# Macaron block on one core: the first norm spread through the weight decode and the first FFN's ticks

## The chip, the cores and the metric

The kernel runs on one NeuronCore of a Trainium2 chip. The metric is the device time of one execution in microseconds (us). Engines are named as in the profile: PE is TensorE's matmul, PEld its weight load, DVE VectorE, ACT ScalarE, POOL GpSimd, SP SyncE, whose queue issues most DMAs.

## What is computed

One macaron block on 2048 tokens of width 256, in float32: half an FFN, a Mamba-2 mixer, half an FFN, each behind a layer norm and added to the residual. The FFN's weights are given as indices into a table of 16 values.

```
x = x + 0.5 * ffn(layernorm(x))     # gate, up: lut[idx] of 688 x 256; down: lut[idx] of 256 x 688
x = x + mamba2(layernorm(x))        # 64 heads of 64, state 128, conv of 4 taps, gated RMS norm
x = x + 0.5 * ffn(layernorm(x))     # the same ffn
ffn(y) = (silu(y @ gate.T) * (y @ up.T)) @ down.T
```

## The kernel before

Each engine has its own program, written out by hand, and semaphores order them. The change lies in the first 135 us: the weight decode and the first ticks of the first FFN. Behind them come the rest of the FFN (24 ticks, and beside them the projections that prepare the mixer), 128 slots of the mixer, and the second FFN.

**Decode.** For each of `gate`, `up` and `down` (in `ORDER`) and each of the 16 table values k, DVE's `pick(i, k)` writes `picked = (idx == k) * lut[k]`, 128x1536, into one of two buffers. PE's `decode(i, k)` adds it, transposed, into three PSUM banks by 12 transposing matmuls; these are 48 steps. Pick s waits until decode s-2 is done (`picked_used`), decode s waits for pick s (`picked_done`). After 16 steps ACT's `weights_hi(i)` rounds the sum to the matmul's reduced float32, and DVE's `weights_lo(i)` keeps the remainder, so that `split_matmul` can multiply in three passes. SP's `spill(i)` then writes both parts to DRAM for the second FFN.

**First norm (`ln1`).** The tokens stand in 16 chunks of 128; four chunks make one of four tiles (T). `vector_stats` (one statistics instruction for each chunk), `vector_variance` (16 aggregates and an addition, for all chunks), ACT's square root, `vector_rstd` (five small chained instructions), `vector_normalise(T)` (four instructions), PE's `tensor_turn(T)` (eight transposes into banks 6 and 7), ACT's `scalar_hi(T)` and DVE's `vector_lo(T)` (two instructions each). All of it stands between the picks and decodes, in blocks: four statistics behind a pick, a whole tile's normalise behind another. A tile's turn waits for the low part of the tile before, since they share banks 6 and 7.

**First FFN.** Tick k is one of 4 tiles times 6 column blocks (`MT`). PE's `ffn_in(k)` makes gate (bank k % 2) and up (bank 2 + k % 2) by 12 matmuls of 512 columns, then `ffn_down(k - 2)` adds into banks 4 and 5. ACT's `ffn_silu`, DVE's `ffn_mult`, ACT's `ffn_hi` and POOL's `ffn_lo` stand between them. ACT and POOL also split the mixer's first weights in the early ticks (`split_x_hi(k)` at ticks 0 to 3), which SP loads into `xw_raw`.

The decode's sums stand in these banks, so tick 0 (banks 0 and 2) waits for the low part of `down`:

```
dec_bank = {"gate": 0, "up": 3, "down": 0}
```

SP's queue issues first the table, then the gate, up and down indices, then the small vectors and the mixer's first weights; ACT's queue issues the four loads of x.

Of the kernel before, what the change touches and what calls it, by code (L numbers as in the profile page):

```python
# [10 lines left out]
F32 = mybir.dt.float32  # L11
# [109 lines left out]
class TileNorm:  # L121
# [55 lines left out]
    def vector_normalise(self, dve, T):  # L177
        if T > 0:
            dve.wait_ge(self.turned, T)
        for s in range(T * CPT, (T + 1) * CPT):  # L180
            self.nc.vector.tensor_scalar(self.xn[:, s % CPT, :], self.x[:, s, :], self.mv[:, s, 0:1],
                                         self.rs[:, s:s + 1], ALU.subtract, ALU.mult).then_inc(self.normed, 1)

    def tensor_turn(self, pe, T, banks=None):
        banks = banks or self.banks
# [15 lines left out]
    def vector_lo(self, dve, T, banks=None):  # L201
        banks = banks or self.banks
        for kt in range(KT):
            dve.wait_ge(self.hi_done, KT * T + kt + 1)
            self.nc.vector.tensor_tensor(self.lo[:, kt, T * TT:(T + 1) * TT], banks[kt],
                                         self.hi[:, kt, T * TT:(T + 1) * TT].bitcast(F32),
                                         ALU.subtract).then_inc(self.lo_done, 1)


def macaron(nc, x, w_in, conv_w, conv_b, dt_bias, a_log, d_param, norm_w, w_out, lut, gate_idx, up_idx, down_idx, out):  # L210
# [179 lines left out]
    halo_in, halo_step, halo_done = sem("halo_in"), sem("halo_step"), sem("halo_done")  # L390
    folded = sem("folded")
    wo_hi_done, wo_lo_done, hid_hi_done, hid_lo_done = [sem(n) for n in ("wo_hi_done", "wo_lo_done", "hid_hi_done", "hid_lo_done")]
    dec_bank = {"gate": 0, "up": 3, "down": 0}
    FFN_TICKS = NT * MT
    AHEAD = 8
    G_TICKS = (4, 7)
# [4 lines left out]
    def dec_psum(n):  # L401

        return psum[:, dec_bank[n]:dec_bank[n] + 3, :].rearrange("p b c -> p (b c)")
# [63 lines left out]
    with nc.Block() as block:  # L467
        @block.sync
        def _(sp):
            sp.dma_start(lut_sb[:], lut.partition_broadcast(P)).then_inc(lut_in, 16)  # L470
            sp.wait_ge(pad_done, 3)
            full = INTER // P
            for n, src in (("gate", gate_idx), ("up", up_idx)):
                sp.dma_start(idx[n][:, 0:full, :],
                             src[0:full * P, :].rearrange("(t p) d -> p t d", p=P)).then_inc(idx_in[n], 16)
                sp.dma_start(idx[n][0:INTER - full * P, full, :], src[full * P:INTER, :]).then_inc(idx_in[n], 16)
            sp.dma_start(idx["down"][:, :, 0:INTER],
                         down_idx.rearrange("(t p) d -> p t d", p=P)).then_inc(idx_in["down"], 16)
            sp.dma_start(w_bc_raw[:], w_in_t[:, :, B_COL:B_COL + 2 * N]).then_inc(w_small_in, 16)
# [31 lines left out]

            def spill(i):
                sp.wait_ge(w_hi_done, i + 1)
                sp.wait_ge(w_lo_done, i + 1)
                for part in ("_hi", "_lo"):
                    sp.dma_start(w_dram[ORDER[i] + part], w[ORDER[i] + part][:].bitcast(F32)).then_inc(spilled, 16)

# [101 lines left out]
        def _(act):  # L619
            def weights_hi(i):  # L620
                act.wait_ge(picked_used, (i + 1) * LUT)
                nc.scalar.activation(w[ORDER[i] + "_hi"][:].rearrange("p a b -> p (a b)"), dec_psum(ORDER[i]),
                                     ACT.Copy).then_inc(w_hi_done, 1)
# [194 lines left out]
                act.wait_ge(rms_var, n + 1)  # L818
                nc.scalar.activation(rms_sd[:, c], rms_ve[:, c], ACT.Sqrt).then_inc(rms_sd_ready, 1)

            for g in range(NT):
                act.dma_start(x_res[:, g * CPT:(g + 1) * CPT, :],
                              x_rows[:, g * CPT:(g + 1) * CPT, :]).then_inc(x_in[g], 16)
            act.wait_ge(vec_in, 32)
            nc.scalar.activation(a_exp[:], a_exp[:], ACT.Exp).then_inc(a_ready, 1)
            ln1.scalar_sqrt(act, 1, 0, NC)
            act.wait_ge(w_small_in, 32)
            act.wait_ge(w_dt_pad, 1)
            nc.scalar.activation(w_bc_hi[:], w_bc_raw[:], ACT.Copy).then_inc(w_small_hi, 1)
            nc.scalar.activation(w_dt_hi[:, :, 0:H], w_dt_raw[:], ACT.Copy).then_inc(w_small_hi, 1)  # L830
            ln1.scalar_hi(act, 0)
            weights_hi(0)
            ln1.scalar_hi(act, 1)
            ln1.scalar_hi(act, 2)
            ln1.scalar_hi(act, 3)
            weights_hi(1)
            weights_hi(2)
            for k in range(FFN_TICKS):
                if k >= 1:
                    ffn_hi(k - 1)  # L840
                ffn_silu(k)
                prep(k)
            ffn_hi(FFN_TICKS - 1)
            act.wait_ge(spilled, 16 * 6)
# [198 lines left out]
        def _(dve):  # L1043
# [8 lines left out]
                nc.vector.tensor_scalar(picked[:, step % 2, :], idx[n][:].rearrange("p a b -> p (a b)"), float(k),  # L1052
                                        lut_sb[:, k:k + 1], ALU.is_equal, ALU.mult).then_inc(picked_done, 1)

            def weights_lo(i):
                n = ORDER[i]
                dve.wait_ge(w_hi_done, i + 1)
                nc.vector.tensor_tensor(w[n + "_lo"][:].rearrange("p a b -> p (a b)"), dec_psum(n),
                                        w[n + "_hi"][:].rearrange("p a b -> p (a b)").bitcast(F32),
                                        ALU.subtract).then_inc(w_lo_done, 1)  # L1060

            def stats1(T):
                dve.wait_ge(x_in[T], 16)
                ln1.vector_stats(T)

            def ffn_mult(k):
                dve.wait_ge(silu_done, k + 1)
# [279 lines left out]
            for i in range(len(ORDER)):  # L1347
                for k in range(LUT):
                    pick(i, k)
                    if i == 0 and k in (3, 5, 7, 9):  # L1350
                        stats1((k - 3) // 2)
                    if (i, k) == (0, 9):
                        ln1.vector_variance(dve, 0, NC)
                    if (i, k) == (0, 11):
                        ln1.vector_rstd(dve, 1, 0, NC)
                        ln1.vector_normalise(dve, 0)
                    if (i, k) == (0, 14):
                        ln1.vector_normalise(dve, 1)
                    if (i, k) == (0, 15):
                        ln1.vector_lo(dve, 0)  # L1360
                    if (i, k) == (1, 1):
                        weights_lo(0)
                    if (i, k) == (1, 3):
                        ln1.vector_lo(dve, 1)
                        ln1.vector_normalise(dve, 2)
                    if (i, k) == (1, 7):
                        ln1.vector_lo(dve, 2)
                        ln1.vector_normalise(dve, 3)
                    if (i, k) == (1, 11):
                        ln1.vector_lo(dve, 3)  # L1370
                    if (i, k) == (2, 1):
                        weights_lo(1)
            weights_lo(2)
            for k in range(FFN_TICKS):
                if k % MT == 2 and k > MT:
                    ffn_add(k // MT - 1)
                ffn_mult(k)
                prep(k)
            dve.wait_ge(chan_in, 80)

# [55 lines left out]
        def _(pe):  # L1436
            def decode(i, k):

                n = ORDER[i]
                if n == "down" and k == 0:  # L1440
                    pe.wait_ge(w_lo_done, 1)
                rows, cols = idx[n].shape[1], idx[n].shape[2] // P
                step = i * LUT + k
                pe.wait_ge(picked_done, step + 1)
                for c in range(cols):
                    for r in range(rows):
                        block_at = c * rows + r
                        src = picked[:, step % 2, (r * cols + c) * P:(r * cols + c + 1) * P]
                        last = nc.tensor.matmul(dec_psum(n)[:, block_at * P:(block_at + 1) * P], src, ident[:],
                                                start=(k == 0 and block_at % 4 == 0), stop=(k == LUT - 1),  # L1450
                                                is_transpose=True, skip_group_check=True)
                last.then_inc(picked_used, 1)

            def turn1(T):
                if T > 0:
                    pe.wait_ge(ln1.lo_done, KT * T)
                ln1.tensor_turn(pe, T)

            def ffn_in(k):
                T, m = divmod(k, MT)  # L1460
                if k == 0:
                    pe.wait_ge(w_lo_done, 3)
                if m == 0:
                    pe.wait_ge(ln1.lo_done, KT * (T + 1))
                for what, b, done, free in (("gate", k % 2, gate_done, silu_done), ("up", 2 + k % 2, up_done, h_done)):
# [76 lines left out]
            def prep(k):  # L1542
# [32 lines left out]
                if k == 23:  # L1575
                    turn_cum(0)
                if k == 24:
                    pe.wait_ge(w_lo_done, 3)
                    proj_bc(2, (2, 3))
                if k == 25:  # L1580
                    pe.wait_ge(cumT_done, 2 * BATCH)
# [131 lines left out]
            for i in range(len(ORDER)):  # L1713
                for k in range(LUT):
                    decode(i, k)
                    if (i, k) == (0, 13):
                        turn1(0)
                    if (i, k) == (1, 1):
                        turn1(1)
                    if (i, k) == (1, 5):  # L1720
                        turn1(2)
                    if (i, k) == (1, 9):
                        turn1(3)
            for k in range(FFN_TICKS):
                ffn_in(k)
                if k >= 2:
                    ffn_down(k - 2)
                prep(k)
# [76 lines left out]
```

## Time and profile before

| | |
|---|---|
| median of 3 runs (lowest, highest) | 1440.45 us (1440.12, 1440.48) |
| the profiled execution: its time, its span | 1438.42 us, 1436.7 us |
| busy in the span: PE, DVE, ACT, POOL | 92%, 82%, 70%, 59% |
| mean granted clock of TensorE | 0.977 |

The shares are means over stages with different limits, so they say nothing on the stage that is changed; that stage is read by itself, in windows and timelines. The profiled execution is 2.03 us below the median of the runs.

### The profile page before, as it was taken

How to read it: one execution, taken by the hardware profiler on the slowest of the kernel's cores; microseconds unless marked ns; L12 is line 12 of the kernel's file. 1: busy time of each engine (PE TensorE's matmuls, PEld its weight loads, DVE VectorE, ACT ScalarE, POOL GpSimd, SP SyncE). 2: the span in 40 equal slices, each digit the busy share in tenths (PEclk: the TensorE clock that was granted, in tenths of full speed). 3: DMA queues.
4: the chain of work that ended last, by engine and by line, in shares of the span. 5: the costliest groups of instructions: out<-in, count | busy, mean ns of one | idle time of the engine just before them, and what ended most of it. 6: DMA issues, size and time to landing. Idle time of an engine off the chain costs nothing.

```text
span 1436.7 us, 26981 instructions
## 1 busy us (share of the span) xinstructions
PE 1320.8 (92%) x8896; PEld 1127.6 (78%) x8896; DVE 1184.9 (82%) x2643; ACT 1001.2 (70%) x2043; POOL 846.8 (59%) x920
## 2 busy tenths in 40 slices
PE   5889886757999999999999999999999999998998
PEld 4788775645888888888888888888888888876887
DVE  5862534575999999999999999999999999997542
ACT  1114434566889888878988888898888889883432
POOL 1005211004678787977878787787878778765322
PEclk9999998988999999999999999999999999998999
DMA  6221000223454355444365454444545534345000
GB/s 131 67 89 37 16 1 15 67 60 78 113 123 106 97 126 119 119 121 114 102 112 129 112 123 119 107 105 123 123 114 119 115 100 119 110 109 201 16 16 30
DMA packets 102090, 136.49 MB, mean 95 GB/s; under 512 B 27744, under 2 KB 49856, under 8 KB 101824
## 3 DMA queue, kind: packets, MB, share of 16 engines
q1 hardware_dynamic: 99840, 132.67, 36.7%
q10 hardware_dynamic: 2112, 2.10, 0.4%
q8 instruction: 73, 1.20, 0.3%
q14 instruction: 65, 0.53, 0.1%
HBM read 124.76 MB, written 9.96 MB: 94 GB/s over the span
## 4 chain that ended last, share of the span: by engine, by line
PE 45%; DVE 25%; issue 11%; ACT 3%; DVEq 0%; POOLq 0%; POOL 0%; ACTq 0%
PE psum L38 10%; PE psum L40 9%; PE psum L39 9%; PE psum L1667 6%; DVE xs L1219 5%; PE psum L1656 4%; DVE inner L1270 4%; PE psum L1644 3%; DVE M L1246 3%; DVE psum L1278 3%; DVE xend L1236 3%; DVE mixed L1300 2%; PE psum L1633 2%; DVE carry L1270 1%; DVE xdt L1229 1%
## 5 line engine op out<-in xcount | busy, mean ns | idle before, releaser
L797 ACT ACTIVATE M<-cum_row,cum_table 128x128 f32<-128x128 f32 x1024 | 312.0, 390 | 0.0
L1219 DVE SCALAR_TENSOR_TENSOR xs<-psum,conv_w_sb,xs 128x509 f32<-128x509 f32 (+2 forms) x384 | 282.9, 737 | 0.4
L958 POOL TENSOR_TENSOR hid_lo<-hid,hid_hi 128x512 fp32r<-128x512 f32 x128 | 206.9, 1616 | 71.4 <-PE psum L40 65.4
L1004 POOL TENSOR_TENSOR hid<-hid,sg 128x512 f32<-128x512 f32 x128 | 165.7, 1294 | 91.8 <-DVE hid L1287 91.7
L990 POOL TENSOR_TENSOR squares<-squares,sq 128x512 f32<-128x512 f32 x124 | 160.2, 1292 | 66.6 <-ACT sq L774 66.6
L1246 DVE TENSOR_TENSOR M<-M,CB 128x1024 f32<-128x1024 f32 x128 | 184.5, 1442 | 0.0
L1667 PE MATMUL psum<-M,xdt 128*64 128x128 f32 x2048 | 140.8, 279 | 18.8 <-DVE psum L1278 18.7
L1667 PEld LDWEIGHTS psum<-M,xdt 128*64 128x64 f32 x2048 | 110.7, 137 | 41.4 <-DVE M L1246 22.9
L779 ACT ACTIVATE sg<-psum 128x512 f32<-128x512 f32 x128 | 75.1, 587 | 96.8 <-PE psum L40 89.2
L811 ACT ACTIVATE xs<-psum,conv_b_sb,conv_w_sb 128x512 f32<-128x512 f32 x128 | 99.1, 775 | 60.8 <-PE psum L40 60.1
L1644 PE MATMUL psum<-xend,B_tok 128*128 128x128 f32 x1024 | 138.7, 279 | 2.0 <-DVE carry L1270 1.1
L909 POOL TENSOR_TENSOR ffn_hidden_lo<-ffn_hidden,ffn_hidden_hi 128x512 fp32r<-128x512 f32 x24 | 30.8, 1282 | 178.9 <-ACT ffn_hidden_hi L629 178.9
L805 ACT ACTIVATE M<-M 128x1024 f32<-128x1024 f32 x128 | 134.5, 1051 | 0.5
L1644 PEld LDWEIGHTS psum<-xend,B_tok 128*128 128x128 f32 x1024 | 126.2, 194 | 6.6 <-issue 4.5
L1270 DVE SCALAR_TENSOR_TENSOR inner<-inner,decay_table,psum 128x64 f32<-128x64 f32 x512 | 117.5, 269 | 0.0
L38 PE MATMUL psum<-xT_hi,gw_hi 128*128 128x512 f32 x256 | 114.6, 447 | 2.2 <-DVE x_res L1077 1.5
L38 PE MATMUL psum<-hid_hi,wo_hi 128*128 128x512 f32 x256 | 101.8, 398 | 11.6 <-ACT eT L708 8.6
L955 POOL CAST hid_hi<-hid 128x512 fp32r<-128x512 f32 x128 | 103.7, 810 | 12.5 <-DVE ez L1143 4.3
L1656 PE MATMUL psum<-CT,inner 128*128 128x128 f32 x768 | 106.7, 275 | 0.9 <-DVE inner L1270 0.9
L1278 DVE TENSOR_TENSOR psum<-psum,e_row 128x512 f32<-128x512 f32 (+1 forms) x128 | 84.2, 658 | 28.4 <-PE psum L1656 27.7
L1656 PEld LDWEIGHTS psum<-CT,inner 128*128 128x128 f32 x768 | 98.5, 192 | 3.9 <-DVE inner L1270 1.4
L40 PE MATMUL psum<-xT_hi,gw_lo 128*128 128x512 f32 x256 | 101.5, 396 | 0.0
(197 smaller groups left out, 3420.2 us busy)
## 6 DMA issues: line engine op xcount, KB each, us to landing
cum_row<-cum_scratch SPq DMA_DIRECT2D x256, 256.0 KB, 4.4
e_row<-e_scratch SPq DMA_DIRECT2D x256, 128.0 KB, 3.3
xw_raw<-L_attn_in_proj_w_dram SPq DMA_DIRECT2D x32, 128.0 KB, 4.8
wo_raw<-L_attn_out_proj_w_dram SPq DMA_DIRECT2D x32, 128.0 KB, 4.5
gw_raw<-L_attn_in_proj_w_dram SPq DMA_DIRECT2D x16, 256.0 KB, 5.6
x_res<-_attn_hidden_states_dram ACTq DMA_DIRECT2D x4, 512.0 KB, 9.2
x_scratch<-x_res SPq DMA_DIRECT2D x4, 512.0 KB, 2.6
x_res<-x_scratch SPq DMA_DIRECT2D x1, 2048.0 KB, 9.2
```

Source lines behind the costliest of these rows:

```text
L38: nc.tensor.matmul(out, l_hi, r_hi, start=start, stop=False, skip_group_check=skip)
L40: return nc.tensor.matmul(out, l_lo, r_hi, start=False, stop=stop, skip_group_check=skip)
L797: last = nc.scalar.activation(M[:, v % 3, h, c * CH:(c + 1) * CH], cum_row[:, v % 2, h, c * CH:(c + 1) * CH], ACT.Relu, bias=scalar_of(CUM ...
L958: nc.gpsimd.tensor_tensor(hid_lo[:], hid[:, v % 2, :], hid_hi[:, v % 2, :].bitcast(F32), ALU.subtract).then_inc(hid_lo_done, 1)
L990: nc.gpsimd.tensor_tensor(squares[:, tile(t)], squares[:, tile(t)], sq[:], ALU.add).then_inc(squares_done, 1)
L1004: nc.gpsimd.tensor_tensor(hid[:, v % 2, :], hid[:, v % 2, :], sg[:, v % 8, :], ALU.mult).then_inc(hid_done, 1)
L1219: nc.vector.scalar_tensor_tensor(xs[:, v % 7, shift:], psum[:, X_BANK + v % 2, 0:TT - shift], tap_of(v, step), xs[:, v % 7, shift:], ALU.m ...
L1246: nc.vector.tensor_tensor(M[:, v % 3], M[:, v % 3], cb, ALU.mult).then_inc(M_done, 1)
L1270: nc.vector.scalar_tensor_tensor(after, before, scalar_of(CHUNK_DECAY, v, chunk, h), psum[:, ST_BANK, c * P + h * HP:c * P + (h + 1) * HP] ...
L1644: last = nc.tensor.matmul(psum[:, ST_BANK, c * P:(c + 1) * P], B_tok[:, t * CPT + c, :], xend[:, c].rearrange("p h q -> p (h q)"), start=T ...
L1656: last = nc.tensor.matmul(psum[:, Y_BANK, c * CH:(c + 1) * CH], before.rearrange("p h q -> p (h q)"), CT[:, tok:tok + CH], start=(c == fir ...
L1667: last = nc.tensor.matmul(psum[h * HP:(h + 1) * HP, Y_BANK, c * CH:(c + 1) * CH], xdt[:, v % 2, c, h, :], M[:, v % 3, h, c * CH:(c + 1) * CH],
```

## The change

Three things move. (1) SP loads the gate indices first, then the table, then x (which ACT's queue loaded before), then the rest as before. (2) Behind a pick stands at most one short instruction: one statistics instruction, one normalise of a chunk, or a third (512 columns) of a weight's low part. The exceptions are the variance behind pick (1, 3) and the reciprocal root behind pick (1, 5). Only tile 0 is turned during the decode; tiles 1 to 3 are normalised, turned and split in ticks 0 to 5. (3) The decode's banks change: gate 3 to 5, up 0 to 2, down 3 to 5. Tick 0 now waits for the low parts of gate and up alone, tick 1 for that of `down`.

```diff
-    dec_bank = {"gate": 0, "up": 3, "down": 0}
+    dec_bank = {"gate": 3, "up": 0, "down": 3}
...
-            sp.dma_start(lut_sb[:], lut.partition_broadcast(P)).then_inc(lut_in, 16)
-            sp.wait_ge(pad_done, 3)
...
+            load_idx("gate", gate_idx)
+            sp.dma_start(lut_sb[:], lut.partition_broadcast(P)).then_inc(lut_in, 16)
+            for g in range(NT):
+                sp.dma_start(x_res[:, g * CPT:(g + 1) * CPT, :],
+                             x_rows[:, g * CPT:(g + 1) * CPT, :]).then_inc(x_in[g], 16)
+            load_idx("up", up_idx)
...
+            weights_hi(0)
+            ln1.scalar_sqrt(act, 1, 0, NC)
             ln1.scalar_hi(act, 0)
-            weights_hi(0)
-            ln1.scalar_hi(act, 1)
-            ln1.scalar_hi(act, 2)
-            ln1.scalar_hi(act, 3)
...
                 ffn_silu(k)
+                if k in (1, 3, 5):
+                    ln1.scalar_hi(act, (k + 1) // 2)
...
+                    if i == 0 and k >= 3:
+                        stats1(k - 3)
+                    if i == 1 and k < 3:
+                        stats1(k + 13)
+                    if (i, k) == (1, 3):
                         ln1.vector_variance(dve, 0, NC)
-                    if (i, k) == (0, 11):
+                    if (i, k) == (1, 5):
                         ln1.vector_rstd(dve, 1, 0, NC)
...
+                    if i == 1 and 6 <= k < 6 + CPT:
+                        ln1.normalise_of(k - 6)
+                    if i == 1 and 10 <= k < 13:
+                        weights_lo(0, k - 10)
+                    if i == 1 and 13 <= k < 13 + KT:
+                        ln1.lo_of(dve, 0, k - 13)
+                    if i == 2 and k in (2, 4, 6):
+                        weights_lo(1, k // 2 - 1)
+            for third in range(3):
+                weights_lo(2, third)
...
                 ffn_mult(k)
+                if k in (0, 2, 4):
+                    ln1.vector_normalise(dve, k // 2 + 1)
+                if k in (1, 3, 5):
+                    ln1.vector_lo(dve, (k + 1) // 2)
...
-                if k == 0:
-                    pe.wait_ge(w_lo_done, 3)
+                if k < 2:
+                    pe.wait_ge(w_lo_done, (6, 9)[k])
...
+                    if (i, k) == (1, 11):
+                        ln1.tensor_turn(pe, 0)
             for k in range(FFN_TICKS):
                 ffn_in(k)
+                if k in (1, 3, 5):
+                    turn1((k + 1) // 2)
```

The built program shows where the instructions stand. On SP's queue, at its start, before:

```order
L470 DMA lut_sb<-L_ffn_lut_dram 128x16
L474 DMA gate_idx_sb<-L_ffn_gate_idx_dram 128x5x256
L476 DMA gate_idx_sb<-L_ffn_gate_idx_dram 48x256
L474 DMA up_idx_sb<-L_ffn_up_idx_dram 128x5x256
L476 DMA up_idx_sb<-L_ffn_up_idx_dram 48x256
```

And now:

```order
L480 DMA gate_idx_sb<-L_ffn_gate_idx_dram 128x5x256
L483 DMA gate_idx_sb<-L_ffn_gate_idx_dram 48x256
L486 DMA lut_sb<-L_ffn_lut_dram 128x16
L488 DMA x_res<-L_attn_hidden_states_dram 128x4x256 x4
L480 DMA up_idx_sb<-L_ffn_up_idx_dram 128x5x256
```

The gate's two loads moved ahead of the table, and x's four stand ahead of the up indices. On DVE, in the up decode, before (`gate_lo` is a weight's low part, `xT_lo` the low part of a turned tile, `xn` a normalised chunk):

```order
L1052 TENSOR_SCALAR picked<-up_idx_sb,lut_sb 128x1536 x2
L1058 TENSOR_TENSOR gate_lo<-psum,gate_hi 128x1536
L1052 TENSOR_SCALAR picked<-up_idx_sb,lut_sb 128x1536 x2
L205 TENSOR_TENSOR xT_lo<-psum,xT_hi 128x512 x2
L181 TENSOR_SCALAR xn<-x_res,ln_mv,ln_rstd 128x256 x4
L1052 TENSOR_SCALAR picked<-up_idx_sb,lut_sb 128x1536 x4
```

And now:

```order
L1062 TENSOR_SCALAR picked<-up_idx_sb,lut_sb 128x1536
L184 TENSOR_SCALAR xn<-x_res,ln_mv,ln_rstd 128x256
L1062 TENSOR_SCALAR picked<-up_idx_sb,lut_sb 128x1536
L1069 TENSOR_TENSOR gate_lo<-psum,gate_hi 128x512
L1062 TENSOR_SCALAR picked<-up_idx_sb,lut_sb 128x1536
```

The blocks of several instructions between picks became one instruction behind each. On PE, from the first decode to the first FFN matmul, before (`xn` is a tile's turn):

```order
L1449 MATMUL psum<-ident,picked 128x128 x168
L190 MATMUL psum<-ident,xn 128x128 x8
L1449 MATMUL psum<-ident,picked 128x128 x48
L190 MATMUL psum<-ident,xn 128x128 x8
L1449 MATMUL psum<-ident,picked 128x128 x48
L190 MATMUL psum<-ident,xn 128x128 x8
L1449 MATMUL psum<-ident,picked 128x128 x48
L190 MATMUL psum<-ident,xn 128x128 x8
L1449 MATMUL psum<-ident,picked 128x128 x264
L38 MATMUL psum<-xT_hi,gate_hi 128x512
```

And now, with the place between ticks 1 and 2 behind the dots:

```order
L1459 MATMUL psum<-ident,picked 128x128 x336
L193 MATMUL psum<-ident,xn 128x128 x8
L1459 MATMUL psum<-ident,picked 128x128 x240
L38 MATMUL psum<-xT_hi,gate_hi 128x512
...
L40 MATMUL psum<-xT_hi,up_lo 128x512
L193 MATMUL psum<-ident,xn 128x128 x8
L38 MATMUL psum<-xT_hi,gate_hi 128x512
```

Three of the four turns left the decode; the first of them now stands behind tick 1.

## Rows read from the trace of the kernel before

**Rows 1.** Windows: window, length, each engine's busy time, granted clock, DMA share, GB/s

```profile
37.50:41.20 3.70, 3.67 (x19) 3.67 (x20) 1.92 (x2) 0.00 (x0) 0.00 (x0) 0.55 0.05 0
101.85:106.30 4.45, 4.45 (x13) 3.54 (x14) 0.00 (x0) 0.90 (x2) 0.00 (x0) 0.62 0.84 352
260.00:1300.00 1040.00, 988.25 (x6863) 835.67 (x6863) 988.68 (x2241) 877.76 (x1852) 757.61 (x835) 0.99 0.45 110
```

**Rows 2.** Waits in 0 to 110 us: total, times, longest

```profile
PE psum L1449 <- DVE picked L1052: 25.0, 11, 13.2
```

**Rows 3.** DMA in 0 to 30 us: rate in 40 slices; issues, KB, us to landing

```profile
GB/s 0 0 2 14 103 249 298 341 370 385 385 388 381 384 389 384 385 409 377 380 336 128 59 40 10 2 2 5 6 7 4 4 5 10 2 0 0 0 0 0
...
x_res<-_attn_hidden_states_dram ACTq DMA_DIRECT2D x4, 512.0 KB, 9.2
...
gate_idx_sb<-L_ffn_gate_idx_dram SPq DMA_DIRECT2D x1, 640.0 KB, 8.3
...
xw_raw<-L_attn_in_proj_w_dram SPq DMA_DIRECT2D x1, 128.0 KB, 38.3
...
gate_idx_sb<-L_ffn_gate_idx_dram SPq DMA_DIRECT2D x1, 48.0 KB, 9.9
...
lut_sb<-L_ffn_lut_dram SPq DMA_DIRECT2D x1, 8.0 KB, 4.7
```

**Rows 4.** Timeline of SP's queue, 0 to 40 us: start, us of issuing, DMA

```profile
0.81 0.39 SPq L470 DMA_DIRECT2D lut_sb<-L_ffn_lut_dram  x1
1.55 0.38 SPq L474 DMA_DIRECT2D gate_idx_sb<-L_ffn_gate_idx_dram  x1
...
29.37 21.94 SPq L498 DMA_DIRECT2D xw_raw<-L_attn_in_proj_w_dram  x1
```

**Rows 5.** Timeline of DVE, 0 to 140 us: start, us, instruction, idle before

```profile
11.99 1.95 DVE L1052 TENSOR_SCALAR picked<-gate_idx_sb,lut_sb 128x1536 f32<-128x1536 int32 x2 [11.99 <-DMA gate_idx_sb<-L_ffn_gate_idx_dram]
...
18.98 1.40 DVE L149 BATCH_NORM_STATS2 ln_stats<-x_res 128x6 f32<-128x256 f32 x4
...
29.91 1.17 DVE L159 BATCH_NORM_AGGREGATE ln_mv<-ln_stats 128x2 f32<-128x6 f32 x16
...
31.20 1.94 DVE L1052 TENSOR_SCALAR picked<-gate_idx_sb,lut_sb 128x1536 f32<-128x1536 int32 x2
33.05 0.24 DVE L171 RECIPROCAL ln_rstd<-ln_sd 128x16 f32<-128x16 f32 x1
...
35.17 1.38 DVE L181 TENSOR_SCALAR xn<-x_res,ln_mv,ln_rstd 128x256 f32<-128x256 f32 x4
...
45.18 1.28 DVE L205 TENSOR_TENSOR xT_lo<-psum,xT_hi 128x512 fp32r<-128x512 f32 x2
...
84.03 1.02 DVE L1052 TENSOR_SCALAR picked<-down_idx_sb,lut_sb 128x1536 f32<-128x1536 int32 x1 [0.32 <-PE psum L1449]
...
100.04 1.76 DVE L1058 TENSOR_TENSOR down_lo<-psum,down_hi 128x1536 fp32r<-128x1536 f32 x1 [3.10 <-ACT down_hi L622]
```

**Rows 6.** Timeline of PE, 0 to 140 us

```profile
13.15 7.50 PE L1449 MATMUL psum<-ident,picked 128*128 128x128 f32 x48 [13.15 <-DVE picked L1052]
...
41.87 1.04 PE L190 MATMUL psum<-ident,xn 128*128 128x128 f32 x8
42.74 1.47 PE L1449 MATMUL psum<-ident,picked 128*128 128x128 f32 x12
...
79.81 18.71 PE L1449 MATMUL psum<-ident,picked 128*128 128x128 f32 x168 [1.50 <-DVE picked L1052]
101.85 0.50 PE L38 MATMUL psum<-xT_hi,gate_hi 128*128 128x512 f32 x1 [3.33 <-DVE down_lo L1058]
...
106.30 0.39 PE L38 MATMUL psum<-xT_hi,gate_hi 128*128 128x512 f32 x1
...
109.09 0.39 PE L38 MATMUL psum<-xT_hi,gate_hi 128*128 128x512 f32 x1
```

**Rows 7.** Timeline of ACT, 0 to 140 us

```profile
112.17 0.42 ACT L641 ACTIVATE xw_hi<-xw_raw 128x256 fp32r<-128x256 f32 x1 [0.88 <-DMA xw_raw<-L_attn_in_proj_w_dram]
```

More of the change, by code:

```diff
@@ L180, in vector_normalise, with normalise_of @@
         for s in range(T * CPT, (T + 1) * CPT):
-            self.nc.vector.tensor_scalar(self.xn[:, s % CPT, :], self.x[:, s, :], self.mv[:, s, 0:1],
-                                         self.rs[:, s:s + 1], ALU.subtract, ALU.mult).then_inc(self.normed, 1)
+            self.normalise_of(s)
+    def normalise_of(self, s):
+        self.nc.vector.tensor_scalar(self.xn[:, s % CPT, :], self.x[:, s, :], self.mv[:, s, 0:1],
+                                     self.rs[:, s:s + 1], ALU.subtract, ALU.mult).then_inc(self.normed, 1)
     def tensor_turn(self, pe, T, banks=None):
@@ L203, in vector_lo, with lo_of @@
         for kt in range(KT):
[L204 to L207, printed above, removed]
+            self.lo_of(dve, T, kt, banks)
+    def lo_of(self, dve, T, kt, banks=None):
+        banks = banks or self.banks
+        dve.wait_ge(self.hi_done, KT * T + kt + 1)
+        self.nc.vector.tensor_tensor(self.lo[:, kt, T * TT:(T + 1) * TT], banks[kt],
+                                     self.hi[:, kt, T * TT:(T + 1) * TT].bitcast(F32),
+                                     ALU.subtract).then_inc(self.lo_done, 1)
 def macaron(nc, x, w_in, conv_w, conv_b, dt_bias, a_log, d_param, norm_w, w_out, lut, gate_idx, up_idx, down_idx, out):
@@ L469, in _, with load_idx @@
         def _(sp):
-            sp.dma_start(lut_sb[:], lut.partition_broadcast(P)).then_inc(lut_in, 16)
-            sp.wait_ge(pad_done, 3)
             full = INTER // P
-            for n, src in (("gate", gate_idx), ("up", up_idx)):
+            def load_idx(n, src):
                 sp.dma_start(idx[n][:, 0:full, :],
                              src[0:full * P, :].rearrange("(t p) d -> p t d", p=P)).then_inc(idx_in[n], 16)
+                sp.wait_ge(pad_done, 3)
                 sp.dma_start(idx[n][0:INTER - full * P, full, :], src[full * P:INTER, :]).then_inc(idx_in[n], 16)
+            load_idx("gate", gate_idx)
[4 more added lines that the diff above has]
+            load_idx("up", up_idx)
             sp.dma_start(idx["down"][:, :, 0:INTER],
@@ L513, in spill @@
                 sp.wait_ge(w_hi_done, i + 1)
-                sp.wait_ge(w_lo_done, i + 1)
+                sp.wait_ge(w_lo_done, 3 * (i + 1))
                 for part in ("_hi", "_lo"):
@@ L819, in rms_sqrt @@
                 nc.scalar.activation(rms_sd[:, c], rms_ve[:, c], ACT.Sqrt).then_inc(rms_sd_ready, 1)
-            for g in range(NT):
-                act.dma_start(x_res[:, g * CPT:(g + 1) * CPT, :],
-                              x_rows[:, g * CPT:(g + 1) * CPT, :]).then_inc(x_in[g], 16)
             act.wait_ge(vec_in, 32)
             nc.scalar.activation(a_exp[:], a_exp[:], ACT.Exp).then_inc(a_ready, 1)
-            ln1.scalar_sqrt(act, 1, 0, NC)
             act.wait_ge(w_small_in, 32)
@@ L1053, in pick, with weights_lo, stats1 @@
                                         lut_sb[:, k:k + 1], ALU.is_equal, ALU.mult).then_inc(picked_done, 1)
-            def weights_lo(i):
+            def weights_lo(i, third):
                 n = ORDER[i]
                 dve.wait_ge(w_hi_done, i + 1)
-                nc.vector.tensor_tensor(w[n + "_lo"][:].rearrange("p a b -> p (a b)"), dec_psum(n),
-                                        w[n + "_hi"][:].rearrange("p a b -> p (a b)").bitcast(F32),
+                c = slice(third * TT, (third + 1) * TT)
+                nc.vector.tensor_tensor(w[n + "_lo"][:].rearrange("p a b -> p (a b)")[:, c], dec_psum(n)[:, c],
+                                        w[n + "_hi"][:].rearrange("p a b -> p (a b)").bitcast(F32)[:, c],
                                         ALU.subtract).then_inc(w_lo_done, 1)
-            def stats1(T):
-                dve.wait_ge(x_in[T], 16)
-                ln1.vector_stats(T)
+            def stats1(s):
+                if s % CPT == 0:
+                    dve.wait_ge(x_in[s // CPT], 16)
+                ln1.stats_of(s)
             def ffn_mult(k):
@@ L1349, in _ @@
                     pick(i, k)
-                    if i == 0 and k in (3, 5, 7, 9):
-                        stats1((k - 3) // 2)
-                    if (i, k) == (0, 9):
+                    if i == 0 and k >= 3:
[3 more added lines that the diff above has]
+                    if (i, k) == (1, 3):
                         ln1.vector_variance(dve, 0, NC)
-                    if (i, k) == (0, 11):
+                    if (i, k) == (1, 5):
                         ln1.vector_rstd(dve, 1, 0, NC)
[L1356 to L1373, printed above, removed]
+                    if i == 1 and 6 <= k < 6 + CPT:
[8 more added lines that the diff above has]
+                weights_lo(2, third)
             for k in range(FFN_TICKS):
@@ L1440, in decode @@
                 if n == "down" and k == 0:
-                    pe.wait_ge(w_lo_done, 1)
+                    pe.wait_ge(w_lo_done, 3)
                 rows, cols = idx[n].shape[1], idx[n].shape[2] // P
@@ L1454, in turn1 @@
             def turn1(T):
-                if T > 0:
-                    pe.wait_ge(ln1.lo_done, KT * T)
+                pe.wait_ge(ln1.lo_done, KT * T)
                 ln1.tensor_turn(pe, T)
@@ L1577, in prep @@
                 if k == 24:
-                    pe.wait_ge(w_lo_done, 3)
                     proj_bc(2, (2, 3))
@@ L1715, in _ @@
                     decode(i, k)
[L1716 to L1723, printed above, removed]
+                    if (i, k) == (1, 11):
+                        ln1.tensor_turn(pe, 0)
             for k in range(FFN_TICKS):
                 ffn_in(k)
+                if k in (1, 3, 5):
+                    turn1((k + 1) // 2)
                 if k >= 2:
```

## The prediction

> **What bounds the kernel now.** The windows come first. From 260 to 1300 us, the mixer, DVE is busy 988.68 of 1040 us [rows 1]. Nothing there is touched, so whatever the front of the program gains or loses should pass through as a shift. The front itself is read from the timelines of PE and DVE. PE transposes from 13.15 us, and its last decode ends at 79.81 + 18.71 = 98.52 us; tick 0 starts at 101.85 and tick 1 at 106.30 [rows 6].
>
> What limits the decode differs along the way. At its end, with nothing but picks on DVE, PE runs 14 steps (x168) in 18.71 us without a gap, 1.336 us a step [rows 6], and DVE idles 0.32 us before each pick, waiting for PE [rows 5]. There PE is the bound. Earlier PE waits for picks: 25.0 us in 11 waits, of which 13.2 is the start [rows 2], so 11.8 us inside the decode. These waits follow the blocks of norm work on DVE. A pick may run only two steps ahead, so a block longer than DVE's spare time stops PE, and PE can't win it back.
>
> DVE's spare time per step is the key number. Two picks in a row last 1.95 us (at 11.99) and one 1.02 (at 84.03) [rows 5], so picks can follow each other every 0.93 us. 1.336 - 0.93 leaves 0.40 us behind each pick in which DVE works for nothing.
>
> **The change part by part.**
>
> *The start.* The first pick starts at 11.99 us and waits for the gate indices [rows 5]. Their large load is issued at 1.55 and lands 8.3 us later, at 9.85; the small one about 2.0 us behind it [rows 3, 4]. Meanwhile x's four loads (512 KB each, landing in 9.2 us at the median) move on ACT's queue [rows 3]. After the change the large load is issued where the table was, at 0.81 [rows 4], and nothing runs beside it. The rate's ramp, in slices of 0.75 us [rows 3], carries 2 + 14 + 103 + 249 + 298 = 666 GB/s times 0.75 us = 500 KB by 5.25 us, and the remaining 155 KB of 655 at 341 GB/s take 0.5 more: 5.7 us. With the 2.0 us of the small load behind it the gate is there at 7.7; the table, issued at about 2.1, lands 4.7 us later [rows 3], at 6.8. I take 7.5 us for the first pick, a gain of **4.5**. The bounds: without the lag of the small load 6.0; with the old transfer time of 8.3 and the lag, 0.81 + 10.3 = 11.1, a gain of 0.9. x's first tile is needed only behind pick 3, over 6 us after the first pick, and the up indices after 16 steps, both later than the 15.75 us by which the rate falls.
>
> The Trainium skill (DMA: Bandwidth & Descriptors, Queues, rings and completion order) says that an engine round-robins between the queues that have work, so x on ACT's queue took turns with the gate. By that page's fit (Anatomy of one DMA: 2.0 us and bytes over 436 GB/s) the gate alone would take an estimated 3.5 us and be there at 4.3, and the sum below would come out some 2 us lower. No row here shows a load that early.
>
> *The decode, first pick to last transpose.* Before: 98.52 - 11.99 = 86.5 us. After, in terms:
> - 48 steps at 1.336: 64.1.
> - First pick to first matmul: 13.15 - 11.99 = 1.2 [rows 5, 6].
> - The slow first steps: x48, four steps, take 7.50 us against 5.34 [rows 6]; 2.2 more.
> - One turn, 41.87 to 42.74: 0.87 [rows 6].
> - Sixteen statistics at 1.40 / 4 = 0.35 and four normalises at 1.38 / 4 = 0.345 [rows 5]: each under 0.40, covered by PE's step. Nothing; if the cover is not there, 5.6 + 1.4 = 7.0.
> - Low parts of 512 columns: 1.28 / 2 = 0.64 each [rows 5], 0.24 over the cover. Eight stand behind picks; the first of tile 0 falls in the turn. Seven times 0.24: 1.7 (uncovered, 2.8 more).
> - The variance block, 29.91 to 31.20: 1.29 - 0.40 = 0.9. The root's chain, 33.05 to 35.17: 2.12 - 0.40 = 1.7 [rows 5].
>
> Together 72.6, a gain of **13.9**. Two of the old blocks of stall stay, variance and root, but each alone. Before, the low clock followed on two such stalls (0.55 from 37.5 to 41.2 us [rows 1]); if it came back it would cost 3.70 x 0.45 = 1.7. ACT's order is no cost: the root's input is written after pick (1, 3), long after `weights_hi(0)` could start.
>
> *The handover.* Before, from the decode's end to tick 1: 106.30 - 98.52 = 7.8 us, because tick 0 waits 3.33 us for `down`'s low part and then needs 4.45 us at a granted clock of 0.62 (mostly the lower of its two levels, 1.2 GHz), against 109.09 - 106.30 = 2.79 for tick 1 [rows 1, 6]. After, tick 0 starts at once, and tick 1 waits for the same two steps: 3.33, and 0.16 because three pieces of 0.64 replace one of 1.76 [rows 5]. 3.5 us, a gain of **4.3**. Tick 0 hides in this wait if it runs at the upper level; at the low one tick 1 starts 1.0 us later.
>
> *The turns in the ticks.* Three turns at 0.87 come back on PE, which has no gap there: **2.6** lost. Normalise and split run on DVE and ACT, which are idle for most of a tick. The normalise of tile 1 follows tick 0's product, while tick 1 is on PE; its turn comes after tick 1, so I price this wait at nothing. What is queued behind a late turn is PE's next tick.
>
> *SP's spill and the mixer's weights.* ACT waited 0.88 us for the third `xw_raw`, until 112.17 [rows 7], 10.3 us after `down_lo`. Put at the same distance it lands at 7.5 + 72.6 + 3.5 + 10.3 = 93.9 and now holds up ACT's next high parts. PE needs them after tick 4, which ends no earlier than 83.6 + 4 x 2.79 + 2 x 0.87 = 96.5, the down projections left out. Nothing, with 2.6 us to spare; at most 1.5 lost.
>
> **Sum:** -4.5 - 13.9 - 4.3 + 2.6 = **-20.1 us**. The profiled execution's 1438.42 becomes 1418.3; the median stands 2.03 above it, so I forecast **1420** (1440.45 - 20.1 = 1420.35).
>
> **The rivals.**
>
> *The inserts are not covered.* If the loop from decode to pick to decode has no slack, each insert delays the next transposes by its full length: 7.0 + 2.8 = 9.8 us more, 1430. For it: the cover is only 0.05 wider than a statistics instruction. Against: DVE's 0.32 us of idling [rows 5] lies exactly where they go. VectorE: DVE Perf Modes (Terms) of the Trainium skill says that the pipe drains after every instruction, which speaks for this rival; the picks here start 0.93 us apart though one lasts 1.02, so the trace shows no pause.
>
> *The gate arrives at the old pace.* Then the start gains 0.9 and the time is 1424. For it: SP alone feeds the queue now. Against: while x's loads land one after another, the rate stays between 370 and 409 GB/s up to 15 us [rows 3].
>
> *More comes of it.* The gate at 6.0 and half of the stalls absorbed by the pick that is ahead: 1.5 + 2.1 more, 1416.5.
>
> *Slower: SP's queue.* x's loads now stand ahead of everything else on SP, whose queue is already stuck: the first `xw_raw` is 21.94 us in issuing and lands 38.3 us after 29.37, at 67.7 [rows 3, 4]. ACT splits it in tick 0, at about 84 us, and ACT's in-order program holds the FFN's high parts until then. Every us past about 88 is a us lost; it decides the sign at 108, a landing 40 us later than before, and at 112 the time would be 1444. Against: the bytes are the same, and x's whole 12 us would only bring 80.
>
> **How the numbers follow.** Forecast 0.65, inserts uncovered 0.10, old pace 0.11, more 0.10, slower by the queue 0.04. From 1414.5 to 1427 the range holds the forecast with its bounds (clock, 1.7 and 1.0; `xw_raw`, 1.5), old pace and most of "more"; it leaves out the uncovered inserts in full and the queue. The kernel's measurement can tell about 0.2%, 2.9 us, from no change; only the queue rival reaches that side, split between same and slower: faster 0.96, same 0.02, slower 0.02.
>
> **What would show it.** First pick near 7.5 us; transposes in the gate decode at 1.34 us a step with the statistics between picks; two gaps on PE of 0.9 and 1.7 in the up decode; last decode near 80, tick 1 near 83.6, and no gap in ticks 2 to 6 beyond the turns; then a constant shift. A late `xw_raw`, PE waiting for picks throughout the gate decode, or a turn that waits for `xn` would make it wrong.

## The result and the profile after

| | before | after |
|---|---|---|
| median (lowest, highest) of 5 runs each | 1440.48 us (1440.12, 1442.92) | 1433.27 us (1430.92, 1435.32) |
| ratio, 95% interval | | 0.9944 [0.9929, 0.9959] |
| the profiled execution: its time, its span | 1438.42 us, 1436.7 us | 1430.92 us, 1429.2 us |
| mean granted clock of TensorE | 0.977 | 0.975 |

The change gains 7.2 us, not 20. The forecast of 1420 is missed and so is its range, by 6 us. The 12.9 us that are missing are less than one gap on PE. One run of experiment 9 (1506.33 us at a granted clock of 0.833) fell into a slow state of the chip and is left out of its numbers.

PE's timeline after the change, beside [rows 6] (start, duration, instruction, count, idle time before with its releaser):

```profile
21.92 16.13 PE L1459 MATMUL psum<-ident,picked 128*128 128x128 f32 x144 [0.42 <-DVE picked L1062]
38.73 11.32 PE L1459 MATMUL psum<-ident,picked 128*128 128x128 f32 x96 [0.68 <-DVE picked L1062]
49.89 1.04 PE L193 MATMUL psum<-ident,xn 128*128 128x128 f32 x8
50.77 0.93 PE L1459 MATMUL psum<-ident,picked 128*128 128x128 f32 x7
67.39 28.39 PE L1459 MATMUL psum<-ident,picked 128*128 128x128 f32 x233 [15.69 <-issue]
...
99.24 0.50 PE L38 MATMUL psum<-xT_hi,gate_hi 128*128 128x512 f32 x1 [0.69 <-DVE down_lo L1069]
...
102.12 1.04 PE L193 MATMUL psum<-ident,xn 128*128 128x128 f32 x8
...
125.84 0.39 PE L38 MATMUL psum<-xT_hi,gate_hi 128*128 128x512 f32 x1
```

Behind the turn of tile 0, in step (1, 12), PE makes seven of twelve transposes and then nothing for 15.69 us. No engine is named as the releaser: "issue" is a wait for nothing that the profile shows. Behind it 233 transposes run to 95.78 without a stop. Tick 1 starts at 99.24 and tick 7 at 125.84.

PE's waits of the kernel after (total, times, longest), beside [rows 2]:

```profile
PE psum L1459 <- issue: 15.7, 1, 15.7
...
PE psum L1459 <- DVE picked L1062: 9.3, 3, 8.2
```

The eleven waits for picks, 25.0 us, have become three, and 8.2 of their 9.3 us is the start. What the change was to remove is gone; one wait of another kind stands in its place.

The windows after, cut at these places (window, length, PE busy with its count, granted clock, DMA share, GB/s):

```profile
51.70:67.39 15.69, 0.00 (x1) 0.59 0.25 75
67.39:71.00 3.61, 3.61 (x17) 0.50 0.80 330
71.00:95.78 24.78, 24.78 (x219) 0.99 0.16 66
95.78:99.24 3.46, 2.77 (x12) 1.00 0.00 0
99.24:125.84 26.60, 26.60 (x157) 1.00 0.23 80
```

The gap costs more than its length. The granted clock falls inside it, to a mean of 0.59, and stands at 0.50, the lower of its two levels, for the first 3.61 us of work behind it.

DVE's timeline after, beside [rows 5]:

```profile
7.02 1.95 DVE L1062 TENSOR_SCALAR picked<-gate_idx_sb,lut_sb 128x1536 f32<-128x1536 int32 x2 [7.02 <-DMA lut_sb<-L_ffn_lut_dram]
...
20.23 1.64 DVE L1062 TENSOR_SCALAR picked<-gate_idx_sb,lut_sb 128x1536 f32<-128x1536 int32 x1
...
23.49 1.02 DVE L1062 TENSOR_SCALAR picked<-gate_idx_sb,lut_sb 128x1536 f32<-128x1536 int32 x1
24.43 0.42 DVE L153 BATCH_NORM_STATS2 ln_stats<-x_res 128x6 f32<-128x256 f32 x1
24.80 1.02 DVE L1062 TENSOR_SCALAR picked<-gate_idx_sb,lut_sb 128x1536 f32<-128x1536 int32 x1
...
39.52 0.24 DVE L171 RECIPROCAL ln_rstd<-ln_sd 128x16 f32<-128x16 f32 x1
...
40.63 1.02 DVE L1062 TENSOR_SCALAR picked<-up_idx_sb,lut_sb 128x1536 f32<-128x1536 int32 x1
```

The first pick starts 4.97 us earlier, and the table is now what comes last. With a statistics instruction between them two picks start 24.80 - 23.49 = 1.31 us apart: PE's step is kept.

The DMA view after, 0 to 14 us, beside [rows 3] (KB, us to landing):

```profile
gate_idx_sb<-L_ffn_gate_idx_dram SPq DMA_DIRECT2D x1, 640.0 KB, 4.4
...
gate_idx_sb<-L_ffn_gate_idx_dram SPq DMA_DIRECT2D x1, 48.0 KB, 4.2
...
lut_sb<-L_ffn_lut_dram SPq DMA_DIRECT2D x1, 8.0 KB, 5.0
```

SP's queue after, beside [rows 4] (start, us of issuing):

```profile
21.88 6.95 SPq L505 DMA_DIRECT2D d_sb<-L_attn_D_param_dram  x2
28.87 26.09 SPq L512 DMA_DIRECT2D xw_raw<-L_attn_in_proj_w_dram  x2
```

What was under way on the DMA side while PE stood? First the DMA view of 23 to 64.5 us (packets, MB, share of 16 engines for each queue):

```profile
DMA packets 8176, 0.17 MB, mean 4 GB/s; under 512 B 7956, under 2 KB 8176, under 8 KB 8176
## 3 DMA queue, kind: packets, MB, share of 16 engines
q1 hardware_dynamic: 8176, 0.17, 10.6%
```

Then the same view of 64.5 to 66.6 us:

```profile
q1 hardware_dynamic: 797, 0.68, 98.1%
q8 instruction: 1, 0.02, 2.9%
q14 instruction: 1, 0.01, 0.9%
```

And the same row of the views of 23 to 26 us and of 26 to 62 us:

```profile
q1 hardware_dynamic: 3910, 0.02, 73.0%
q1 hardware_dynamic: 3834, 0.02, 4.7%
```

In the first 3 us about half of the 8176 packets pass; by its landing (18.78 + 7.4 = 26.2 us) most of them are the 4096 pieces of `norm_sb`, 4 bytes each. Then, for 36 us, nothing moves but 3834 tiny packets, about 106 in a us: the two loads of `d_sb`, 64 partitions of 32 elements of 4 bytes, with a stride of two in the source, so 4096 pieces. Not one packet of the kind "instruction" is among them. Near 64 us they end. Then one packet on q14 (at 64.6) and one on q8 (16 KB of instructions, at 65.2) come through, and 2.2 us later PE goes on.

That the packets on q8 are PE's is an inference: the whole trace has 73 of them and 17,792 matmuls and weight loads of PE, 244 to a packet; and in all seven traces with the short loads each wait of this kind in the decode ends 2.2 to 2.4 us behind one of them.

The kernel before met the same place. PE's timeline of before, rows that I had not read as a hint:

```profile
66.95 0.71 PE L1449 MATMUL psum<-ident,picked 128*128 128x128 f32 x5
67.95 10.37 PE L1449 MATMUL psum<-ident,picked 128*128 128x128 f32 x91 [0.28 <-issue]
```

The trace records 349 transposes ahead of this wait in the kernel before and 351 ahead of the gap after. Before, PE got there at 67.7 us and waited 0.28 us; after the change it gets there at 51.7. One row of the kernel before doesn't fit a full stop: in its DMA view of 23 to 64.5 us one q8 packet comes through (at 33.2 us), in the middle of the same two loads:

```profile
q8 instruction: 1, 0.02, 0.1%
```

**Theory.** The next portion of PE's instructions arrives at an absolute time, 67 us, set by the two `d_sb` loads: its request is not served while their short descriptors drain. **Rivals.** The decode is limited by something in its new order (a pick, a bank, a semaphore that the trace doesn't name); or SP's stuck queue is to blame; or the gap has a fixed length behind a place in the program.

### The profile page after: what moved, and what is told of

It is laid out like the page before. It is cut to its first block, busy times and chain, and to the rows that moved or that the text cites. A ratio compares the mean times of both kernels' runs of the same rounds, so it can differ in the third digit from the quotient of the medians.

```text
span 1429.2 us, 26987 instructions
## 1 busy us (share of the span) xinstructions
PE 1316.4 (92%) x8896; PEld 1125.0 (79%) x8896; DVE 1188.7 (83%) x2649; ACT 1000.6 (70%) x2043; POOL 847.6 (59%) x920
## 4 chain that ended last, share of the span: by engine, by line
PE 45%; DVE 23%; issue 11%; ACT 3%; POOL 2%; DVEq 0%; POOLq 0%; ACTq 0%
PE psum L38 11%; PE psum L40 9%; PE psum L39 9%; DVE xs L1231 5%; PE psum L1675 5%; PE psum L1664 4%; DVE inner L1282 4%; PE psum L1652 3%; DVE M L1258 3%; DVE xend L1248 2%; DVE psum L1290 2%; DVE mixed L1312 2%; PE psum L1641 2%; DVE carry L1282 1%; DVE xdt L1241 1%
```

## The experiments

**1. The loads made whole: `after_d`.** The changed kernel with `d_param` loaded once, contiguous, and spread by two POOL copies; the values in `d_sb` are the same.

```diff
-                d_pairs = d_param.rearrange("(k two) -> two k", two=2)
-                for half in range(2):
-                    sp.dma_start(d_sb[half * HP:(half + 1) * HP, :], d_pairs[half].partition_broadcast(HP)).then_inc(chan_in, 16)
+                sp.dma_start(d_all[:], d_param.partition_broadcast(P)).then_inc(d_in, 16)
...
+            for half in range(2):
+                rows = slice(half * HP, (half + 1) * HP)
+                nc.gpsimd.tensor_copy(d_sb[rows, :], d_all[rows].rearrange("p (k two) -> p two k", two=2)[:, half]).then_inc(d_done, 1)
```

> The changed kernel, but D_param is loaded once as 64 values a partition (128 long descriptors in place of 4096 of 4 bytes) and spread to d_sb by two POOL copies. Theory (PE's instruction fetch is held until the two d_sb loads have drained): the 15.7 us gap on PE in the up decode goes, the decode ends near 80 us, the time is 1417.6 us (1415 to 1420). Rival (PE's fetch is late by its own place in the program, whatever the loads do): the gap stays and the time is 1433 us.

Measured: 1416.5 us (1414.89 to 1417.87) against 1439.9, ratio 0.9836 [0.9817, 0.9855]. PE's timeline and waits of this kernel:

```profile
50.77 27.18 PE L1466 MATMUL psum<-ident,picked 128*128 128x128 f32 x240
```

```profile
PE psum L1466 <- DVE picked L1068: 9.1, 3, 8.0
```

Its SP queue, and its DMA view of 23 to 64.5 us:

```profile
21.54 3.12 SPq L505 DMA_DIRECT2D d_all<-L_attn_D_param_dram  x1
24.70 0.95 SPq L512 DMA_DIRECT2D xw_raw<-L_attn_in_proj_w_dram  x2
```

```profile
q1 hardware_dynamic: 5525, 2.41, 21.7%
q8 instruction: 2, 0.03, 0.3%
q14 instruction: 1, 0.01, 0.1%
```

The gap is gone: 240 transposes in one piece, where the kernel after has 7, a hole and 233. The instruction packets now come inside this window; narrower windows of the same view put q8's at 35.1 and 49.7 us, ahead of PE, and q14's at 36.9, between them. Nothing in the order of the decode is to blame. The decode ends at 77.95, tick 1 starts at 81.42 and tick 7 at 108.01, where the kernel after has 125.84.

**2. The same edit in the kernel before: `before_d`.**

> The kernel before with the same replacement of the d_sb loads. Theory: PE reaches the same place at 67.7 us and waits 0.28 us there, so the time stays within 1.5 us of 1440.5. Against the theory would be a gain of several us: then the loads cost the kernel before something else.

Measured: 1440.02 us (1435.99 to 1441.65) against 1439.9, ratio 1.0 [0.999, 1.0009]. The "issue" wait is gone here too:

```profile
67.35 2.78 PE L1456 MATMUL psum<-ident,picked 128*128 128x128 f32 x24
```

So the loads cost the kernel before nothing that can be measured. Their price of 16.8 us (1433.27 - 1416.5; 15.6 by the two ratios) appears only when PE comes early.

**3. The loads on another queue: `after_d_act`.** The changed kernel with the two loads moved from SP's queue to ACT's.

```diff
-                    sp.dma_start(d_sb[half * HP:(half + 1) * HP, :], d_pairs[half].partition_broadcast(HP)).then_inc(chan_in, 16)
+                    act.dma_start(d_sb[half * HP:(half + 1) * HP, :], d_pairs[half].partition_broadcast(HP)).then_inc(chan_in, 16)
```

> The changed kernel with the two d_sb loads on ACT's queue in place of SP's. If the DMA engine that drains them is what holds the fetch: the gap stays within some us of 15.7, 1431 to 1435 us. If a stuck SP queue is what holds it: the gap goes, about 1418 us. In both cases xw_raw should land tens of us earlier where only the queue was in its way.

Measured, one run: 1428.58 us. PE's timeline, SP's queue, and a row of the DMA view of 23 to 64.5 us:

```profile
61.97 8.20 PE L1460 MATMUL psum<-ident,picked 128*128 128x128 f32 x46 [10.71 <-issue]
```

```profile
28.93 32.87 SPq L509 DMA_DIRECT2D xw_raw<-L_attn_in_proj_w_dram  x2
```

```profile
norm_sb<-L_attn_norm_w_dram SPq DMA_DIRECT2D x1, 16.0 KB, 41.7
```

The gap stays at its place, 5 us shorter; the short packets, issued 4 to 6 us earlier than on SP's queue, end near 60 us here, and the q8 packet comes at 59.6. So the loads need not stand in SP's queue to hold up PE. The run does not clear that queue, though: it is stuck here too, 32.87 us in issuing `xw_raw` against 26.09 above. `norm_sb`, on SP's queue, lands 41.7 us after its issue in place of 7.4, with no load of `d_sb` on its queue: the loads hold up another queue's transfers as well as instructions. `xw_raw` landed at 63.1 us in place of 67.4, not tens of us earlier, and the time is lower than I had put down.

**4. The loads cut in quarters: `after_d_split`.** As many short descriptors, at the same place in SP's queue, in eight loads of 512. The theory that it tests came from experiment 5, which was run first.

```diff
-                    sp.dma_start(d_sb[half * HP:(half + 1) * HP, :], d_pairs[half].partition_broadcast(HP)).then_inc(chan_in, 16)
+                    for c in range(4):
+                        sp.dma_start(d_sb[half * HP:(half + 1) * HP, 8 * c:8 * c + 8],
+                                     d_pairs[half, 8 * c:8 * c + 8].partition_broadcast(HP)).then_inc(chan_in, 16)
```

> The changed kernel with each of the two d_sb loads cut into four of 512 short descriptors, so that the same 4096 descriptors stay in the same place of SP's queue. Theory, mended by the doubled loads (a fetch asked for while such a load drains is served at the end of that one load, not of all of them): PE's gap shrinks to at most 5 us, the time is 1418 to 1423 us. Rival (the fetch waits until all of the short descriptors are through, 66 us): the gap stays near 15.7, 1433 us.

Measured, one run: 1420.26 us.

```profile
53.00 17.25 PE L1461 MATMUL psum<-ident,picked 128*128 128x128 f32 x137 [2.84 <-issue]
```

The short packets drain until about 62 us, yet the q8 packet comes at 50.7. So it isn't the sum of the short descriptors that counts: with smaller loads the wait is shorter. Whether that goes by the size of one load or by how many stand ahead of the request isn't shown.

**5. The loads doubled: `after_d_twice`.** The two loads are issued a second time, into a buffer that nothing reads.

> The changed kernel with the two d_sb loads issued a second time into a tile that nothing reads, behind the first. Theory: the drain takes 39 us longer, PE's gap grows from 15.7 to about 55 us at the same instruction, the time is about 1472 us. Rival (fetch late by its own place): gap 15.7 us, 1433 us. The mixer's first weights wait behind the same loads, so tick 0 would be late as well where PE's gap does not hide it.

Measured, one run: 1443.31 us.

```profile
67.88 17.55 PE L1464 MATMUL psum<-ident,picked 128*128 128x128 f32 x127 [16.60 <-issue]
92.40 14.34 PE L1464 MATMUL psum<-ident,picked 128*128 128x128 f32 x106 [6.97 <-issue]
```

```profile
68.03 24.01 SPq L516 DMA_DIRECT2D xw_raw<-L_attn_in_proj_w_dram  x2
```

Neither forecast held, a gap of 55 us or an unchanged time. The first gap ends at 67.88, as without the second pair, though the short packets now go on until about 103 us. A second gap stands 127 transposes later (254 instructions with their weight loads), and ends at 92.40, while short packets are still under way. So a request doesn't wait for all the short loads; which of them it waits for, and by what mechanism, stays open (below). SP's queue, issuing `xw_raw` until 92.04, is stuck for 24 us beyond the first gap's end, and in the kernel after it had issued `xw_raw` at 54.96, 12 us before PE went on. So a stuck SP queue by itself isn't what PE waits for.

**6. The old start in the changed kernel: `after_old_start`.** The gap still there; the table first and x on ACT's queue again, as in the kernel before.

> The changed kernel, its two short-descriptor loads as they are, with the old start (table first, x on ACT's queue, first pick near 11.5 us). If PE's next instructions come at an absolute time set by the loads, the 4.9 us that the start gives in the repaired kernel are worth nothing here: the first half of the decode comes 4 to 5 us later, the gap on PE shrinks from 15.7 to about 11 us and still ends at 66 to 68, and the time is that of the changed kernel, 1433 (1430.5 to 1435). Rival: the gap is a fixed length behind a place in the program; then it stays 15.7, ends near 72, and the time is 1437 to 1439.

Measured: 1434.81 us (1432.03 to 1436.45), ratio to before 0.9965 [0.9951, 0.9978], against 0.9944 for the kernel after: 0.2%, with intervals that overlap. DVE's and PE's timelines:

```profile
11.23 1.95 DVE L1062 TENSOR_SCALAR picked<-gate_idx_sb,lut_sb 128x1536 f32<-128x1536 int32 x2 [11.23 <-DMA gate_idx_sb<-L_ffn_gate_idx_dram]
```

```profile
53.99 0.93 PE L1459 MATMUL psum<-ident,picked 128*128 128x128 f32 x7
68.68 3.68 PE L1459 MATMUL psum<-ident,picked 128*128 128x128 f32 x16 [13.76 <-issue]
```

The first pick is 4.2 us later than in the kernel after, PE reaches the gap 3.2 us later, and tick 7 (127.57) is only 1.7 us later. The gap gives way, to 13.76 us and not to the 11 that I had put down: a fixed length would have ended at 70.6. That it ends 1.3 us later than in the kernel after, where I had expected no delay, goes with the loads: here the last `d_sb` load leaves SP at 30.08, 1.2 us later than the 28.87 above. The same holds in all five traces with these two loads whole on SP's queue: it has issued them at 28.87 to 30.08 us, and PE ends its first wait 38.4 to 38.6 us after that.

**7. The old banks in the changed kernel: `after_old_banks`.** The handover as before, behind the gap.

```diff
-    dec_bank = {"gate": 3, "up": 0, "down": 3}
+    dec_bank = {"gate": 0, "up": 3, "down": 0}
...
-                if k < 2:
-                    pe.wait_ge(w_lo_done, (6, 9)[k])
+                if k == 0:
+                    pe.wait_ge(w_lo_done, 9)
```

> The changed kernel, its loads as they are, with the old banks (gate 0 to 2, up 3 to 5, down 0 to 2) and tick 0 waiting for all low parts of down. The handover lies behind the gap, so what the banks give is kept whole: 4.5 us slower than the changed kernel, 1437.8 (1436 to 1440), with the same gap of 15 to 16 us at the same place. Rival: a gap of 11 us or less, or no loss from the banks, would say that the place or the length hangs on something else than the loads.

Measured: 1439.28 us (1435.82 to 1442.1), ratio 0.9996 [0.9986, 1.0005].

```profile
67.90 4.35 PE L1459 MATMUL psum<-ident,picked 128*128 128x128 f32 x24 [16.98 <-issue]
```

Tick 1 starts at 104.54, 5.3 us later than in the kernel after, and the time is 6.0 us longer, more than the 4.5 that I had put down. The gap is longer than expected (PE gets there 0.8 us earlier) and ends 0.5 us later, with the loads. What is won behind the gap is kept in full; of what is won ahead of it (experiment 6), tick 7 keeps 1.7 of 4.2 us, about 1.2 of them because the loads themselves are issued earlier.

**8 and 9. Two terms of the sum, without the gap.** `after_d` with the old start, and `after_d` with the old banks (the edits of 6 and 7).

> after_d with the start alone undone: the table first, then the gate indices, x on ACT's queue. The start's term, as measured between the two traces (first pick 11.99 before, 7.0 after): 4.5 to 5.2 us slower than after_d, 1421 to 1422. Rival (the start is hidden by a later wait, for the fetch or for the mixer's weights): the same as after_d, 1416.5.

> after_d with the old banks and the old wait of tick 0 for down's low part. Theory (the handover's term, 4.3 us): tick 1 starts 7.8 us after the decode's end in place of 3.5, with tick 0 partly at the low clock; 4.3 us slower than after_d, 1420 to 1421. Rival (only the work of tick 0 at the full clock moves): 2.8 us slower, 1419.

Measured, against 1438.98 of before: old start 1419.96 us, ratio 0.9870 [0.9853, 0.9886]; old banks 1420.09 us (three runs), ratio 0.9867 [0.985, 0.9883]; `after_d` has 0.9836 [0.9817, 0.9855]. By the ratios the start is worth 0.34%, 4.9 us, and the handover 0.31%, 4.5 us. Both differences have the sign and about the size that was forecast, but the intervals touch, and the medians alone give 3.5 and 3.6 us. In the trace of the old start, tick 7 begins at 111.25, 3.2 us later than in `after_d`, though the first pick is 4.3 us later.

## Why the prediction was wrong

**The step that failed** is the decode's term, "48 steps at 1.336". It lets PE run from first to last transpose with its next instruction always at hand. They were not at hand: 15.69 us at step (1, 12), and 2.0 us behind it at the low clock (233 transposes took 28.39 us; at the pace of `after_d`, 27.18 / 240 each, they take 26.4). That is 17.7 us; taking the loads away gave back 16.8. So the decode took 88.76 us, from 7.02 to 95.78, in place of 72.6.

I had seen the cause and priced it in the wrong place. The fourth rival, "Slower: SP's queue", which called that queue "already stuck", looked at who waits for the late `xw_raw`, and rightly found no one of weight. It didn't ask what else is held up while the same short packets drain. The hint was the wait of 0.28 us for "issue" in the kernel before. A short wait looks like a small cost, but it says that the two sides met at 67.9 us, and that whoever comes earlier will stand. The change brings PE there 16.0 us earlier (67.67 - 51.70), and 15.69 of them were lost.

**What held**, point by point:
- *Start*, forecast 4.5: 4.97 at the first pick, and 3.2 to 4.9 of the time in experiment 8. The gate's large load landed at 0.81 + 4.4 = 5.2 us, between my 5.7 and the estimate of 4.3 from the Trainium skill (DMA: Bandwidth & Descriptors, Anatomy of one DMA), whose fit is given there for DMAs that GpSimd issues, while SP issues this one. The small load landed at 5.8, 0.5 behind it and not 2.0, and the table, at 1.96 + 5.0 = 6.96, now sets the first pick. So the prediction's "some 2 us lower" for a gate at 4.3 was wrong too: its own 6.8 for the table left 0.7.
- *Decode without the gap*, forecast 72.6 from first pick to last transpose: 88.76 - 15.69 = 73.1, and 71.2 in `after_d`. The statistics were covered; the rival "inserts not covered" falls with the picks 1.31 us apart. Of the two forecast waits, the variance's 0.9 was 0.68, and the root's 1.7 did not come: its chain took 40.63 - 39.52 = 1.11 us, not 2.12, and left no wait on PE. PE's third wait, 0.42 at 21.92 in the gate decode, was not forecast; the pick before it took 1.64 us in place of 1.02.
- *Handover*, forecast 3.5 from the decode's end to tick 1: 3.46, and 3.6 to 4.5 us gained in experiment 9 (forecast 4.3). Tick 0 was hidden, at full clock.
- *Turns in the ticks*, forecast 2.6 lost: tick 1 to tick 7 took 26.60 us against 130.21 - 106.30 = 23.91, 2.7 more. No turn waited.
- *The sum*, -20.1: without the short loads tick 7 starts at 108.01, 22.2 us earlier than before, and the median is 1416.5, inside the range.

**What is not settled.** Tick 7 comes only 4.4 us earlier after the change, while the median gains 7.2. The stretch from tick 7 to the mixer's first convolution has the same instructions, but took 129.87 us before, 126.93 after and 131.34 in `after_d`, at granted clocks of 0.93, 0.96 and 0.92. PE has pauses there, and these three executions differ by up to 4.4 us in it; what decides it was not tried.

## What to carry to other kernels

A short wait for nothing that the profile shows, on an engine that is about to be made faster, can be an arrival time and not a cost: look at which DMA ends just then. Before pulling a stage forward, look for transfers made of thousands of tiny pieces that stay in flight beside it for tens of us, even when nobody waits for their data; load contiguously and rearrange on an idle engine. Time won ahead of such a point is worth little unless it also brings the transfer forward, and time won behind it all of it, so ask of each term of a sum on which side it lies.

## What the runs showed of the hardware

PE's instructions come by DMA, in packets of 16 KB (by the inference above), and such a packet can be held for tens of us by small loads of the kernel. Two loads of 2048 pieces of 4 bytes held PE's next packet until 65.2 us on SP's queue and until 59.6 on ACT's; eight loads of 512 only until 50.7. Without them a packet came at 35.1. If that is the one that came at 65.2 in the kernel after (in both traces the packet ahead of it came between 22.4 and 22.6), the loads held it for an estimated 30 us, of which PE felt 15.69. Not every packet is held so long: in the kernel before one came through at 33.2, while the same loads drained.

The Trainium skill (DMA: Bandwidth & Descriptors, Queues, rings and completion order) says that a DMA engine takes turns between the queues that have work, at the end of each packet of at most 64 descriptors. At 106 pieces in a us, a turn of 64 would be an estimated 0.6 us. The gaps of 15.69 and 2.84 us differ from that by far, so whatever holds the request is not this rule alone. The same section puts the runtime's refill on queue row 14, while the packets that PE goes on behind are on q8 in every trace here; q14's came 0.5 us ahead of one in the kernel after and 0.65 us behind it in experiment 3. Whether the request waits in a ring of one DMA engine, or where descriptors are made, stays open: the doubled loads let the first request through while they drained, and their second gap ends with no load's end.

The loads were slow as well as obstructive: from 26 to 62 us their pieces kept the queue at 4.7% of the sixteen engines, 75% of the time of one, and SP's next two DMAs were 26.09 us in issuing; with one contiguous load these two take 0.95 us. The small pieces alone don't explain the pace: `norm_sb` is 4096 pieces of 4 bytes as well, and in the 3 us in which most of these pass the queue stands at 73.0%. Why the pieces of `d_sb` go one behind the other isn't shown.
